# Attention values of two heads in one matmul of 128 columns, and a copy shared by two engines

## The chip, the cores and the metric

The kernel runs on all eight cores of one Trainium2 chip, the same program on each with its own data. A core has a matrix engine (TensorE, PE in the profile; PEld are its weight loads), a vector engine (VectorE, DVE), a scalar engine (ScalarE, ACT), GpSimd (POOL) and a queue that issues DMAs (SyncE, SP). They meet through semaphores. The metric is the time of the slowest core, in microseconds.

## The reference

A cross-attention of 16 heads of 8 channels over 256 tokens comes first, then a stack of six layers on (4, 256, 128) tokens. A layer is a local attention of 16 heads of 64 channels in windows of 32 tokens, where a window sees itself and the window before it, and a gated feed-forward with GELU. What matters here is the middle of a layer's attention:

```python
bk2, bv2 = (look(bk), look(bv))          # keys, values of the window before and of this one
sim = jnp.einsum('bhwie,bhwje->bhwij', bq, bk2) * QK_SCALE
sim = jnp.where(mask, -jnp.finfo(sim.dtype).max, sim)
attn = jax.nn.softmax(sim, -1)
out = jnp.einsum('bhwij,bhwje->bhwie', attn, bv2)
return out.reshape(b, h, n, d)           # then out @ Wo
```

All of it is float32; a float32 matmul of the program stands as two weight loads and two matmuls in the trace.

## The kernel before

A batch of four sequences goes to eight cores, so that each core has one half of a sequence and two windows more, eight windows ("slots") of 32 tokens. A layer is done in groups of windows, named (layer, part): layer 0 has parts 0, 1 and 2, the later ones parts 1 (MIDDLE) and 2 (LAST), 13 groups in all. A group asks for three windows, but (0, 0) for two and (1, 1) for four. Two sets of PSUM banks (`SET`, `ATT`) are used by turns, with two banks shared (`SHARED`), so that two groups are in work at once: while one is in its feed-forward, the next is in its queries, keys and scores.

For each group the stages are: `fill` (L733: queries and keys, then values, from the tokens), `take` and `square` on ScalarE, `cosines` and `rotate` on GpSimd (L562, L571), `sines` (L1259), `square_sums` (L1247) and `unit` (L1268) on VectorE, `turn_qk` (L750: transposes of queries and keys) with `copy_qkT` (L1034), `scores` (L774), softmax with `shift`, `exponents`, `sums` (L1289) and `weigh` (L1297), `turn_probs` (L1303: VectorE's transpose of the probabilities), `values` (L801), `copy_attT` (L1047, ScalarE), `out_project` (L823), `add_x1` (L1318), the norm (L840, L847, L1327, L1331), `gate` and `up` (L859), `gelus` (L1072), `inner` (L1340), `down` (L877) and `new_x` (L1347), which starts the next layer's fill.

Every engine goes through its stages in an order written out by hand: `STARTS` and `WHEN` give each stage of each group a planned time, and `run` sorts each engine's stages by it. An engine takes its instructions in that order and waits where a semaphore is not yet there.

In `values` the 16 heads of a window lie as four quarters of four heads: a quarter `q` has its keys on partitions 32q to 32q + 31 and its result in PSUM bank `banks[q]`, and in it two pairs of heads, an even and an odd one. Before, every head of a pair has a matmul of its own: 32 rows (keys) by 64 columns (channels) of values are the weights, at `tile_position=(WIN * q, HDIM * odd)`, and 32 or 64 columns of turned probabilities move, as a window's keys serve one window of queries or two. Eight such tiles of the array (four row strips, two column halves) are in turn. The result is 2 x 32 x n columns in each of four banks, even heads on partitions 0 to 63, odd ones on 64 to 127, and one copy by ScalarE takes all of it:

```python
mm = nc.tensor.matmul(ps[HDIM * odd:HDIM * odd + HDIM, banks[q], col:col + n_cols],
                      v_row[rows, slot + 1, d:d + HDIM],
                      turned[rows, odd, pair, keys:keys + n_cols], ...,
                      tile_position=(WIN * q, HDIM * odd))
```

`out_project` waits for that copy (`attT_out`), and so does the next user of the shared banks (`wait_users`). After `down` some groups have spacers, matmuls of one column on zeros (`SPACERS`, L881).

Of the kernel before, what the change touches and what calls it, by code (L numbers as in the profile page):

```python
# [252 lines left out]
def build(nc, pack_a, pack_b, pack_w, pack_c, mask, Wqkv, Wo, W1, W2, columns, out):  # L253
    with ExitStack() as stack:
# [6 lines left out]
        def signal(name, stage, per=1):  # L261
            return Signal(sem(name), stage, per)
# [99 lines left out]
        def attT(at):  # L362
            lo, n = 2 * ROW * ASKED[at][0], len(ASKED[at])
            return cos_flat[:, lo:lo + ROW * n]


        ps = stack.enter_context(nc.psum_tensor("ps", [P, 8, 512], F32))
# [52 lines left out]
        weighed, pT_done = signal("weighed", "weigh"), signal("pT_done", "turn_probs")  # L420
        pv_mm, attT_out = signal("pv_mm", "values"), signal("attT_out", "copy_attT")
        y_mm, x1_done = signal("y_mm", "out_project"), signal("x1_done", "add_x1", 2)
# [153 lines left out]
        def _(pe):  # L576
# [202 lines left out]
            def values(at, _):  # L779
# [11 lines left out]
                for pair in range(2):  # L791
                    for slot in range(first - 1, last + 1):
                        lo, hi = max(slot, first) - first, min(slot + 1, last) - first
                        keys = WIN * (2 * (slot - first) + 1) if slot >= first else 0
                        n_cols = WIN * (hi - lo + 1)
                        col = WIN * n * pair + WIN * lo
                        for q in range(QUARTERS):
                            rows = slice(WIN * q, WIN * q + WIN)
                            for odd in range(2):
                                d = HDIM * (2 * pair + odd)  # L800
                                mm = nc.tensor.matmul(ps[HDIM * odd:HDIM * odd + HDIM, banks[q], col:col + n_cols],  # L801
                                                      v_row[rows, slot + 1, d:d + HDIM],
                                                      turned[rows, odd, pair, keys:keys + n_cols],
                                                      start=(pair == 0 and slot < first), stop=True, skip_group_check=True,
                                                      tile_position=(WIN * q, HDIM * odd))
                mm.then_inc(pv_mm.sem, 1)
# [62 lines left out]
            def down(at, _):  # L869
# [10 lines left out]
                for _ in range(SPACERS[at]):  # L880
                    nc.tensor.matmul(ps[0:1, ATT[SET[at]][1], 0:1], still[:, 0:1], still[:, 0:1], start=True, stop=True)  # L881

# [45 lines left out]
        def _(act):  # L928
# [114 lines left out]
            def copy_attT(at, _):  # L1043
                n = len(ASKED[at])
                wait(act, pv_mm, at)
                first = BANKS[SET[at]][0]
                nc.scalar.copy(attT(at).rearrange("p (q r) -> p q r", q=QUARTERS), ps[:, first:first + QUARTERS, 0:2 * WIN * n])\  # L1047
                    .then_inc(attT_out.sem, 1)

# [33 lines left out]
        def _(dve):  # L1083
# [216 lines left out]
            def turn_probs(at, _):  # L1300

                wait(dve, weighed, at)
                nc.vector.transpose(probsT(at), probs(at)).then_inc(pT_done.sem, 1)  # L1303

            def put_x(at, put, ready):

                lo, n = tokens(at)
                put(slice(0, HALF), slice(lo, lo + n)).then_inc(ready.sem, 1)
                put(slice(HALF, P), slice(lo + 1, lo + n + 1)).then_inc(ready.sem, 1)
# [34 lines left out]
            def new_x(at, _):  # L1344
# [5 lines left out]
                if CARRY // WIN - 1 in ASKED[at]:  # L1350
                    carry_over(xs, x_ready.sem, x_ready.after(at), carry_x)

            run({"add_second": add_second, "norm_second": norm_second, "start_second": start_second, "square_sums": square_sums, "sines": sines, "unit": unit, "shift": shift, "sums": sums, "weigh": weigh,
                 "turn_probs": turn_probs, "add_x1": add_x1, "normalise": normalise, "inner": inner,
                 "new_x": new_x})
# [107 lines left out]
```

## Time and profile before

| what | us |
|---|---|
| median of three runs | 303.24 (302.42 to 305.84) |
| the profiled execution | 302.33 |
| its span, on the slowest core (core 6) | 300.6 |
| spans of the other cores | 292.5 to 298.5 |
| TensorE busy on core 6 | 242.7 (81%) |
| VectorE, ScalarE, GpSimd busy | 205.8, 182.2, 135.3 |

Times in the rows count from the span's start on core 6. In a row of the timeline stand the start, the length, the engine, the line, the operation with its output and inputs, the number of records merged and, in brackets, the idle time ahead of it with what ended it. "issue" is a wait for nothing that the profile shows. The granted clock is a share of 2.4 GHz, so 0.50 is 1.2 GHz.

### The profile page before, as it was taken

The numbers are of one execution on the slowest core, as the hardware profiler recorded it, in microseconds if no ns is written. First come the engines' busy times: TensorE is split into PE (matmuls) and PEld (weight loads), VectorE is DVE, ScalarE is ACT, GpSimd is POOL, SyncE is SP. The second block draws the span as 40 slices with busy tenths as digits, with TensorE's granted clock in tenths as the row PEclk, the third lists the DMA queues.
The fourth block names the chain that finished last, engine by engine and source line by source line (L and its number), as shares of the span: only waits on it lengthen the run. The fifth ranks groups of instructions, "written<-read, shape, count | busy, mean of one in ns | idle before, by whom it ended". The sixth has DMA issues, their size and how long they took to land.

```text
span 300.6 us, 11251 instructions; the slowest of 8 cores (292.5 to 300.6 us)
## 1 busy us (share of the span) xinstructions
PE 242.7 (81%) x4876; PEld 152.5 (51%) x4880; DVE 205.8 (68%) x416; ACT 182.2 (61%) x352; POOL 135.3 (45%) x114
## 2 busy tenths in 40 slices
PE   5868977978896986788869797795987988868895
PEld 1635431446863563544646555464454664526763
DVE  1497538986668759587696785953758868587524
ACT  2455536784485686576765766764567675793264
POOL 4330576997017705908439181490451808190000
PEclk9575599998597899997999989996699999995799
DMA  5995000002400211024220502215022000400000
GB/s 141 343 323 187 2 1 2 1 5 88 126 2 4 70 17 63 2 53 161 74 75 9 207 2 74 77 8 206 0 75 76 2 4 2 133 17 2 4 2 13
DMA packets 14096, 19.95 MB, mean 66 GB/s; under 512 B 1696, under 2 KB 10464, under 8 KB 13920
## 3 DMA queue, kind: packets, MB, share of 16 engines
q1 hardware_dynamic: 13760, 19.07, 20.3%
q8 instruction: 39, 0.64, 0.9%
q10 hardware_dynamic: 288, 0.17, 0.2%
q14 instruction: 9, 0.07, 0.1%
HBM read 19.14 MB, written 0.10 MB: 64 GB/s over the span
## 4 chain that ended last, share of the span: by engine, by line
PE 44%; issue 18%; DVE 14%; POOL 13%; ACT 10%; DMA 2%; DVEq 0%; POOLq 0%; ACTq 0%
PE ps L733 9%; POOL by_cos L562 6%; PE ps L823 5%; PE ps L859 5%; PE ps L801 5%; PE ps L750 4%; POOL by_sin L571 4%; PE ps L774 3%; DVE xmax L1143 3%; ACT qkT L1034 2%; PE ps L667 2%; ACT L1076 2%; DMA in_a<-pack_a 2%; PE ps L877 2%; PE ps L766 1%
## 5 line engine op out<-in xcount | busy, mean ns | idle before, releaser
L562 POOL TENSOR_TENSOR by_cos<-raw,rot_cos 128x512 f32<-128x512 f32 x41 | 52.2, 1282 | 105.0 <-ACT raw L995 104.9
L733 PE MATMUL ps<-w_qkv,xs 128*32 128x512 f32 (+1 forms) x656 | 69.6, 540 | 12.7 <-DVE xs L1347 6.8
L571 POOL TENSOR_TENSOR by_sin<-by_sin,by_cos 128x512 f32<-128x512 f32 x41 | 52.0, 1282 | 5.3 <-DVE by_sin L1259 3.5
L995 ACT COPY raw<-ps 128x512 f32<-128x512 f32 x41 | 23.9, 584 | 24.1 <-PE ps L733 24.0
L733 PEld LDWEIGHTS ps<-w_qkv,xs 128*32 128x32 f32 x656 | 18.1, 114 | 38.4 <-issue 22.6
L1259 DVE TENSOR_TENSOR by_sin<-ps,rot_sin 128x512 f32<-128x512 f32 x41 | 27.5, 681 | 10.8 <-ACT raw L995 10.2
L1034 ACT COPY qkT<-ps 128x512 f32<-128x512 f32 x41 | 23.3, 586 | 17.2 <-PE ps L750 17.1
L1268 DVE SCALAR_TENSOR_TENSOR by_sin<-ps,by_sin 128x512 f32<-128x512 f32 x41 | 26.8, 686 | 7.0 <-ACT ps L1024 4.5
L750 PE MATMUL ps<-in_a,by_sin 128*128 128x128 f32 x164 | 26.4, 298 | 6.0 <-DVE by_sin L1268 4.5
L801 PEld LDWEIGHTS ps<-raw,v_row 32*64 32x64 f32 x1664 | 20.7, 150 | 18.5 <-DVE raw L1303 16.6
L801 PE MATMUL ps<-raw,v_row 32*64 32x64 f32 (+1 forms) x1664 | 22.4, 250 | 9.0 <-DVE raw L1303 7.7
L1247 DVE TENSOR_REDUCE ps<-squares 128x8 f32<-128x512 f32 x41 | 26.7, 683 | 0.5 <-ACT squares L1015 0.5
L823 PEld LDWEIGHTS ps<-by_cos,w_o 128*64 128x64 f32 x416 | 20.4, 149 | 11.6 <-issue 11.4
L750 PEld LDWEIGHTS ps<-in_a,by_sin 128*128 128x128 f32 x164 | 19.0, 150 | 14.2 <-DVE by_sin L1268 11.9
L823 PE MATMUL ps<-by_cos,w_o 128*64 128x96 f32 (+2 forms) x416 | 23.3, 266 | 2.9 <-ACT by_cos L1047 2.0
L1015 ACT ACTIVATE squares<-raw 128x512 f32<-128x512 f32 x41 | 24.7, 630 | 0.7
L859 PE MATMUL ps<-ffn_in,w 128*128 128x96 f32 (+2 forms) x156 | 21.6, 292 | 1.0 <-DVE ffn_in L1331 0.9
L859 PEld LDWEIGHTS ps<-ffn_in,w 128*128 128x128 f32 x156 | 19.2, 198 | 4.9 <-DVE ffn_in L1331 3.3
L1278 DVE TENSOR_REDUCE row_max<-ps 128x6 f32<-128x384 f32 (+2 forms) x26 | 14.3, 551 | 8.1 <-PE ps L774 8.0
L541 POOL TENSOR_TENSOR rot_cos<-in_c 128x768 f32<-128x768 f32 (+2 forms) x6 | 12.3, 2051 | 16.5 <-DVE q_grp L1159 16.4
L1327 DVE TENSOR_TENSOR normed<-ps,rstd 128x96 f32<-128x96 f32 (+2 forms) x13 | 3.4, 258 | 23.6 <-ACT rstd L1056 23.5
L774 PE MATMUL ps<-qkT 64*32 64x64 f32 x1248 | 16.4, 232 | 3.4 <-issue 3.4
(125 smaller groups left out, 385.2 us busy)
## 6 DMA issues: line engine op xcount, KB each, us to landing
w_qkv<-Wqkv SPq DMA_DIRECT2D x18, 512.0 KB, 6.3
w_o<-Wo SPq DMA_DIRECT2D x6, 512.0 KB, 3.9
in_c<-pack_c SPq DMA_DIRECT2D x1, 2048.0 KB, 14.6
w<-W SPq DMA_DIRECT2D x6, 341.0 KB, 3.1
w<-W SPq DMA_DIRECT2D x6, 192.0 KB, 4.0
in_w<-pack_w SPq DMA_DIRECT2D x1, 384.0 KB, 8.2
in_a<-pack_a SPq DMA_DIRECT2D x1, 320.0 KB, 5.0
in_w<-pack_w SPq DMA_DIRECT2D x1, 256.0 KB, 7.3
```

The lines of the kernel that those rows point to most:

```text
L562: nc.gpsimd.tensor_tensor(by_cos[:, slot].rearrange("p (k h d) -> p k h d", k=2, d=HDIM), raw[:, slot].rearrange("p (k h d) -> p k h d", k ...
L571: nc.gpsimd.tensor_tensor(by_sin[:, slot], by_sin[:, slot], by_cos[:, slot], ALU.add).then_inc(rot_done.sem, 1)
L733: mm = nc.tensor.matmul(ps[WIN * q:WIN * q + WIN, FILL[n % 2], width * i:width * i + width], xs[:, WIN * slot:WIN * slot + WIN], weights[: ...
L750: mm = nc.tensor.transpose(ps[:, turn_bank(at, part), P * b:P * b + P], by_sin[:, slot, P * b:P * b + P], ident)
L774: mm = nc.tensor.matmul(ps[cols, banks[odd], lo:lo + 2 * WIN], qkT[rows, slot + 1, pair, cols], qkT[rows, slot:slot + 2, 2 + pair, cols], ...
L801: mm = nc.tensor.matmul(ps[HDIM * odd:HDIM * odd + HDIM, banks[q], col:col + n_cols], v_row[rows, slot + 1, d:d + HDIM], turned[rows, odd, ...
L823: mm = nc.tensor.matmul(ps[c:c + HALF, ATT[SET[at]][0], T_Y:T_Y + n], w_o[:, a, c:c + HALF], attT(at)[:, n * a:n * a + n], start=(a == 0), ...
L859: mm = nc.tensor.matmul(ps[0:fs, ATT[SET[at]][up], P * j:P * j + n], w_1[:, f:f + fs], ffn_in[:, SET[at], 0:n], start=True, stop=True)
L1034: nc.scalar.copy(qkT[:, slot + 1], ps[:, turn_bank(at, part), :].rearrange("p (b i) -> p b i", b=4))\
L1247: nc.vector.tensor_reduce(ps[:, ATT[SET[at]][1], col:col + 8], squares[:, n % SQUARES].rearrange("p (h d) -> p h d", d=HDIM), AX.X, ALU.ad ...
L1259: nc.vector.tensor_tensor(in_halves(by_sin[:, slot]), src[:, :, :, ::-1], table.to_broadcast([P, 2, PER_Q, 2, HDIM // 2]), ALU.mult).then_ ...
L1268: nc.vector.scalar_tensor_tensor(by_head, head_rows(ps[:, ATT[SET[at]][1], col:col + 8], HDIM), 1e12, by_head, ALU.min, ALU.mult).then_inc ...
```

## The change

A matmul now takes the values of both heads of a pair as its weights, 32 rows by 128 columns, and the turned probabilities of both heads as its moving columns, 2 x 32 or 2 x 64. Of the 128 partitions by 2 x n columns that come out, the even head's channels with the even head's probabilities and the odd head's with the odd head's are wanted; the other two quarters (one head's values by the other's probabilities) are written and not read. A bank then holds 4 x 32 x n columns. For three windows that is 384, below the columns that the bank keeps for other numbers (`T_NORM2` = 400); for four it would not fit, so `by_pairs` leaves (1, 1) on the old path. The two wanted quarters lie on different partitions and columns, so two copies take them: ScalarE the even heads (64 partitions), VectorE the odd ones. `attT_out` counts two per group. The spacers' output goes to the first bank of the set in place of the second.

```diff
+        def by_pairs(at):
+            return 4 * WIN * len(ASKED[at]) <= T_NORM2
+
+        def of_head(at, odd):
+
+            n, first = len(ASKED[at]), BANKS[SET[at]][0]
+            rows = slice(HDIM * odd, HDIM * odd + HDIM)
+            both = ps[rows, first:first + QUARTERS, 0:4 * WIN * n].rearrange("p q (a o m) -> p q a o m", a=2, o=2)
+            return attT(at)[rows].rearrange("p (q a m) -> p q a m", q=QUARTERS, a=2), both[:, :, :, odd, :]
...
-        pv_mm, attT_out = signal("pv_mm", "values"), signal("attT_out", "copy_attT")
+        pv_mm, attT_out = signal("pv_mm", "values"), signal("attT_out", "copy_attT", 2)
...
                         for q in range(QUARTERS):
                             rows = slice(WIN * q, WIN * q + WIN)
-                            for odd in range(2):
-                                d = HDIM * (2 * pair + odd)
-                                mm = nc.tensor.matmul(ps[HDIM * odd:HDIM * odd + HDIM, banks[q], col:col + n_cols],
-                                                      v_row[rows, slot + 1, d:d + HDIM],
-                                                      turned[rows, odd, pair, keys:keys + n_cols],
-                                                      start=(pair == 0 and slot < first), stop=True, skip_group_check=True,
-                                                      tile_position=(WIN * q, HDIM * odd))
+                            both = ps[:, banks[q], 0:4 * WIN * n].rearrange("p (a o m) -> p a o m", a=2, o=2)
+                            mm = nc.tensor.matmul(both[:, pair, :, WIN * lo:WIN * lo + n_cols],
+                                                  v_row[rows, slot + 1, 2 * HDIM * pair:2 * HDIM * pair + 2 * HDIM],
+                                                  turned[rows, :, pair, keys:keys + n_cols],
+                                                  start=(pair == 0 and slot < first), stop=True, skip_group_check=True,
+                                                  tile_position=(WIN * q, 0))
...
-                    nc.tensor.matmul(ps[0:1, ATT[SET[at]][1], 0:1], still[:, 0:1], still[:, 0:1], start=True, stop=True)
+                    nc.tensor.matmul(ps[0:1, ATT[SET[at]][0], 0:1], still[:, 0:1], still[:, 0:1], start=True, stop=True)
...
                 wait(act, pv_mm, at)
+                if by_pairs(at):
+                    nc.scalar.copy(*of_head(at, 0)).then_inc(attT_out.sem, 1)
+                    return
...
+            def copy_attT(at, _):
+
+                if by_pairs(at):
+                    wait(dve, pv_mm, at)
+                    nc.vector.tensor_copy(*of_head(at, 1)).then_inc(attT_out.sem, 1)
```

On TensorE, the values of group (2, 1) stood in the order of its instructions between two fills (L733) as these rows; a row has the line, the operation, the output and inputs, its shape (partitions by columns) and how often it comes in a row, and names every float32 matmul once:

```order
L733 MATMUL ps<-w_qkv,xs 32x512 x8
L801 MATMUL ps<-raw,v_row 64x32 x8
L801 MATMUL ps<-raw,v_row 64x64 x16
L801 MATMUL ps<-raw,v_row 64x32 x16
L801 MATMUL ps<-raw,v_row 64x64 x16
L801 MATMUL ps<-raw,v_row 64x32 x8
L733 MATMUL ps<-w_qkv,xs 32x512 x4
L823 MATMUL ps<-by_cos,w_o 64x96 x16
```

There they are now half as many, in the same place; the lines of the changed kernel have other numbers:

```order
L743 MATMUL ps<-w_qkv,xs 32x512 x8
L821 MATMUL ps<-raw,v_row 128x2x32 x4
L821 MATMUL ps<-raw,v_row 128x2x64 x8
L821 MATMUL ps<-raw,v_row 128x2x32 x8
L821 MATMUL ps<-raw,v_row 128x2x64 x8
L821 MATMUL ps<-raw,v_row 128x2x32 x4
L743 MATMUL ps<-w_qkv,xs 32x512 x4
L843 MATMUL ps<-by_cos,w_o 64x96 x16
```

Sixty-four matmuls with 64 output partitions are 32 with 128, and nothing else on TensorE has moved. On VectorE, behind the transpose of the probabilities of (2, 1), the sines and sums of squares of (2, 2) stood thus:

```order
L1303 STREAM_TRANSPOSE raw<-raw 128x768
L1259 TENSOR_TENSOR by_sin<-ps,rot_sin 128x512 x2
L1247 TENSOR_REDUCE ps<-squares 128x8 x2
L1259 TENSOR_TENSOR by_sin<-ps,rot_sin 128x512
```

Now the new copy (L1332) stands between the two sums of squares:

```order
L1326 STREAM_TRANSPOSE raw<-raw 128x768
L1282 TENSOR_TENSOR by_sin<-ps,rot_sin 128x512 x2
L1270 TENSOR_REDUCE ps<-squares 128x8
L1332 COPY by_cos<-ps 64x768
L1270 TENSOR_REDUCE ps<-squares 128x8
L1282 TENSOR_TENSOR by_sin<-ps,rot_sin 128x512
```

The second sum and what follows it now come after a copy that waits for the matmuls. In group (3, 2), on the same engine, it stands behind all three sums of squares of the next group, (4, 1), and ahead of `unit` (L1291 in the changed kernel):

```order
L1326 STREAM_TRANSPOSE raw<-raw 128x768
L1282 TENSOR_TENSOR by_sin<-ps,rot_sin 128x512 x2
L1270 TENSOR_REDUCE ps<-squares 128x8 x3
L1332 COPY by_cos<-ps 64x768
L1291 SCALAR_TENSOR_TENSOR by_sin<-ps,by_sin 128x512 x3
```

Before, the sums and `unit` followed each other there. ScalarE's order is as it was; its copies have 64 partitions in place of 128 in the twelve groups.

## Rows read from the trace of the kernel before

**Rows 1.** Cores: span and mean granted clock.

```profile
core 6: 300.6 us, clock 0.881
```

**Rows 2.** The page's fourth part: the chain that ended last, by engine, by line.

```profile
PE 44%; issue 18%; DVE 14%; POOL 13%; ACT 10%; DMA 2%; DVEq 0%; POOLq 0%; ACTq 0%
PE ps L733 9%; POOL by_cos L562 6%; PE ps L823 5%; PE ps L859 5%; PE ps L801 5%; PE ps L750 4%; POOL by_sin L571 4%; PE ps L774 3%; DVE xmax L1143 3%; ACT qkT L1034 2%; PE ps L667 2%; ACT L1076 2%; DMA in_a<-pack_a 2%; PE ps L877 2%; PE ps L766 1%
```

**Rows 3.** The same chain in order of time: start, length, what.

```profile
250.61 1.54 PE ps L801 x98
252.15 1.00 PE ps L733 x8
```

**Rows 4.** Timeline of core 6, group (2, 1).

```profile
156.89 1.54 PE L801 MATMUL ps<-raw,v_row 32*64 32x32 f32 x128 [1.32 <-DVE raw L1303]
...
157.93 1.26 DVE L1247 TENSOR_REDUCE ps<-squares 128x8 f32<-128x512 f32 x2
...
158.37 1.06 PE L733 MATMUL ps<-w_qkv,xs 128*32 128x512 f32 x8
158.47 0.80 ACT L1047 COPY by_cos<-ps 128x768 f32<-128x768 f32 x1 [1.21 <-PE ps L801]
...
159.41 1.82 PE L823 MATMUL ps<-by_cos,w_o 128*64 128x96 f32 x32
...
160.11 0.69 DVE L1259 TENSOR_TENSOR by_sin<-ps,rot_sin 128x512 f32<-128x512 f32 x1 [0.92 <-ACT raw L995]
```

**Rows 5.** Timeline of TensorE: transposes, scores and gate with up.

```profile
163.12 1.09 PE L750 MATMUL ps<-in_a,by_sin 128*128 128x128 f32 x8
...
166.28 1.17 PE L774 MATMUL ps<-qkT 64*32 64x64 f32 x96
...
167.38 1.46 PE L859 MATMUL ps<-ffn_in,w 128*128 128x96 f32 x12
...
180.11 0.66 PE L750 MATMUL ps<-in_a,by_sin 128*128 128x128 f32 x4 [0.23 <-DVE by_sin L1268]
...
206.19 2.66 PE L859 MATMUL ps<-ffn_in,w 128*128 128x96 f32 x12
```

**Rows 6.** Timeline of TensorE: cross-attention scores, 32 rows by 128 columns.

```profile
20.52 0.79 PE L627 MATMUL ps<-k_grp,q_grp 32*128 32x256 f32 x4
...
25.05 0.81 PE L627 MATMUL ps<-k_grp,q_grp 32*128 32x256 f32 x8
```

**Rows 7.** Stretches of core 6: length, busy by engine (PE first), clock, DMA.

```profile
94.25:96.40 2.15, 2.15 (x132) 2.09 (x136) 2.15 (x4) 0.06 (x1) 0.96 (x1) 0.50 0.00 0
206.19:208.85 2.66, 2.66 (x14) 2.40 (x12) 1.11 (x2) 1.12 (x4) 0.00 (x0) 0.50 0.56 226
276.20:279.61 3.41, 2.19 (x133) 2.02 (x130) 2.65 (x5) 1.04 (x2) 0.00 (x0) 0.81 0.00 0
```

**Rows 8.** Timeline of core 6: groups (0, 0) and (3, 2).

```profile
64.80 1.18 PE L801 MATMUL ps<-raw,v_row 32*64 32x32 f32 x96
...
66.56 0.56 DVE L1280 TENSOR_TENSOR raw<-ps,row_max 128x384 f32<-128x384 f32 x1
...
216.38 1.54 PE L801 MATMUL ps<-raw,v_row 32*64 32x32 f32 x128
...
217.81 1.87 DVE L1247 TENSOR_REDUCE ps<-squares 128x8 f32<-128x512 f32 x3
```

**Rows 9.** Timeline of TensorE: records ahead of which it waited for nothing shown.

```profile
205.83 0.43 PE L774 MATMUL ps<-qkT 64*32 64x64 f32 x5 [2.85 <-issue]
...
278.85 0.76 PE L801 MATMUL ps<-raw,v_row 32*64 32x32 f32 x50 [1.22 <-issue]
```

**Rows 10.** The page's third part: a DMA queue's packets, MB, share.

```profile
q8 instruction: 39, 0.64, 0.9%
```

**Rows 11.** Groups of VectorE by line and shape: busy, mean ns, idle before.

```profile
L1303 DVE STREAM_TRANSPOSE raw<-raw 128x768 f32<-128x768 f32 x11 | 10.7, 975 | 0.2
L1297 DVE TENSOR_TENSOR raw<-raw,ps 128x768 f32<-128x768 f32 x11 | 10.5, 954 | 0.4
```

More of the change, by code:

```diff
@@ L796, in values @@
                         col = WIN * n * pair + WIN * lo
+                        if not by_pairs(at):
+                            for q in range(QUARTERS):
+                                rows = slice(WIN * q, WIN * q + WIN)
+                                for odd in range(2):
+                                    d = HDIM * (2 * pair + odd)
+                                    mm = nc.tensor.matmul(ps[HDIM * odd:HDIM * odd + HDIM, banks[q], col:col + n_cols],
+                                                          v_row[rows, slot + 1, d:d + HDIM],
+                                                          turned[rows, odd, pair, keys:keys + n_cols],
+                                                          start=(pair == 0 and slot < first), stop=True, skip_group_check=True,
+                                                          tile_position=(WIN * q, HDIM * odd))
+                            continue
                         for q in range(QUARTERS):
                             rows = slice(WIN * q, WIN * q + WIN)
-                            for odd in range(2):
-                                d = HDIM * (2 * pair + odd)
-                                mm = nc.tensor.matmul(ps[HDIM * odd:HDIM * odd + HDIM, banks[q], col:col + n_cols],
-                                                      v_row[rows, slot + 1, d:d + HDIM],
-                                                      turned[rows, odd, pair, keys:keys + n_cols],
-                                                      start=(pair == 0 and slot < first), stop=True, skip_group_check=True,
-                                                      tile_position=(WIN * q, HDIM * odd))
+                            both = ps[:, banks[q], 0:4 * WIN * n].rearrange("p (a o m) -> p a o m", a=2, o=2)
+                            mm = nc.tensor.matmul(both[:, pair, :, WIN * lo:WIN * lo + n_cols],
+                                                  v_row[rows, slot + 1, 2 * HDIM * pair:2 * HDIM * pair + 2 * HDIM],
+                                                  turned[rows, :, pair, keys:keys + n_cols],
+                                                  start=(pair == 0 and slot < first), stop=True, skip_group_check=True,
+                                                  tile_position=(WIN * q, 0))
                 mm.then_inc(pv_mm.sem, 1)
@@ L1045, in copy_attT @@
                 wait(act, pv_mm, at)
+                if by_pairs(at):
+                    nc.scalar.copy(*of_head(at, 0)).then_inc(attT_out.sem, 1)
+                    return
                 first = BANKS[SET[at]][0]
                 nc.scalar.copy(attT(at).rearrange("p (q r) -> p q r", q=QUARTERS), ps[:, first:first + QUARTERS, 0:2 * WIN * n])\
-                    .then_inc(attT_out.sem, 1)
+                    .then_inc(attT_out.sem, 2)
             def deviation(at, _):
@@ L1353, in _ @@
             run({"add_second": add_second, "norm_second": norm_second, "start_second": start_second, "square_sums": square_sums, "sines": sines, "unit": unit, "shift": shift, "sums": sums, "weigh": weigh,
-                 "turn_probs": turn_probs, "add_x1": add_x1, "normalise": normalise, "inner": inner,
+                 "turn_probs": turn_probs, "copy_attT": copy_attT, "add_x1": add_x1, "normalise": normalise, "inner": inner,
                  "new_x": new_x})
```

## The prediction

> **What bounds the kernel now.** I read the cores first. The time is that of the slowest core, core 6, at a mean clock of 0.881 [rows 1]. Then the page: on the chain that ended last TensorE has the largest share, 44%, with 5% for L801, the probabilities times values [rows 2]. Then the chain in order of time, where one sees how a group ends: L801 (1.54 us), and after it the next group's fill at L733 [rows 3]. The timeline of group (2, 1) shows what hangs on L801: it starts when VectorE's transpose has ended, is 1.54 us long for 128 recorded matmuls (64 in the program; each float32 one is two records), and two things follow its end: the fill, which TensorE takes in order, at 158.37, and ScalarE's copy at 158.47, which takes 0.80 and releases L823 at 159.41 [rows 4]. The copied queries of that fill go through GpSimd and VectorE to the scores of the next group, the copied attention through L823 to the feed-forward. Both chains of a half layer pass L801, so a longer L801 moves both.
>
> **What the matmuls cost after the change.** Twelve of the thirteen groups take the new path; (1, 1), with four windows, keeps the old one. In eleven of them 128 records become 64, in (0, 0) 96 become 48. The question is what sets 1.54 us. Two answers are open.
>
> By the pace of records: the scores, 96 records whose loads have 32 columns, take 1.17 us, so 12.2 ns each; L801, whose loads have 64, takes 12.0 ns each [rows 4, 5]. The pace does not follow the load's width, so at full clock it looks like a cost per instruction. Half as many records would then take about 0.77 us, with the last one's tail about 0.9.
>
> By the weight loads: the transposes at L750 take 1.09 us for eight and 0.66 for four, so a further matmul with 128 columns moving costs 0.108 us in one strip of the array, and what the four have beyond that, 0.23, is the last one's tail. At L859 twelve records with 96 columns moving, loading 8 x 128 + 4 x 85 = 1364 columns, take 1.46 us; with a tail of 0.24, 1.22/1364 = 0.89 ns per loaded column, 0.114 us for 128 [rows 5]. The new stage has 16 loads of 128 columns in each of its four row strips, and their matmuls move 64 or 128 columns. The cross-attention's 32x128 matmuls show that row strips work beside each other: eight records on four strips take 0.81 us, four records on two take 0.79 [rows 6]. So strips are free, but within a strip it is 16 x 0.108 to 0.114, 1.73 to 1.82, and the tail: 1.97 to 2.06 us. I take 2.00. In the old form one strip held two column halves that loaded beside each other, which the new form gives up: the instructions halve and each strip's load time doubles.
>
> The Trainium skill, "TensorE: Matmul & The Clock Gate", section "LDWEIGHTS (loading the stationary operand)", says that a load is paid by its columns and that one of 32 rows costs what one of 128 rows costs, columns divided by 1.2 GHz. By that, 16 loads are an estimated 1.71 us, and it speaks against this change; the trace has the pace for 128 rows in float32 (0.114 us), and for 32 rows only the cross-attention's rows above, whose tiles the program types float32r.
>
> I take the loads as the limit, since they are measured at the width that matters. The bounds per stage are -0.64 (0.9) and +0.52 (2.06). The taken value is +0.46 at full clock. At half clock the old stage is 2.15 us and L859 takes 2.66 [rows 5, 7]: by the same working (2.66 - 0.3) / 1364 x 2048 + 0.3 = 3.84, with 0.3 assumed for the tail there; by proportion to 2.00 it is less, and I take 3.75, so +1.6.
>
> The sum over core 6: eight groups at full or nearly full clock at +0.46 make 3.7; (0, 1) and (0, 2), both at half clock before (2.15 us [rows 7] stands for the two), 3.2; (0, 0) has four rounds fewer, 2.00 - 4 x 0.108 = 1.57 against 1.18 [rows 8], 0.4. Group (5, 1) is another matter: its 3.41 us [rows 7] hold a gap of 1.22 us in which TensorE waits for nothing the profile shows [rows 9]. It lies amid the densest stretch of records, as does one of 2.85 us amid the scores at 205.83 [rows 9], and instructions come in blocks by a queue of their own, 39 with 0.64 MB [rows 10]. With 752 matmuls and as many loads fewer the blocks end elsewhere. The new stage spreads 64 matmuls over 2.0 us where the old one put 128 into 1.54, so I expect no gap in it: about 2.2 us, as the clock is lower for a part of it, -1.2. Together **+6.1**. For the gap at 205.83, in a stage the change doesn't touch, I count nothing, as it may move to other scores.
>
> **What the copies cost.** ScalarE's copy has half the partitions but the same 768 elements in each, so it stays at 0.80. VectorE's has no row before. Its nearest is L1297, 768 elements per partition in 0.954 us [rows 11]; the bounds are 0.80, as on ScalarE, and 0.975, as the transpose of that size [rows 11]. I take 0.95. L823 now waits for both, so it starts 0.15 later wherever VectorE is free when L801 ends. In group (2, 1) it is: the second sum of squares, which ran until 159.19 [rows 4], now stands behind the copy. The copy starts at about 158.95, ends at 159.9; behind it are that sum (0.68), the sines of the third window, which began at 160.11 when ScalarE had copied the fill [rows 4] and now begin some 0.46 later, and its sum. The first is done by 160.6, so little more is late there. Nine groups are of this kind: 9 x 0.15 = 1.4. In (0, 0) the copy stands behind two maxima and subtractions; the last ends at 67.12 [rows 8], the copy of 512 elements at about 67.8, while L801, longer by 0.4, ends at 66.4 and ScalarE's shorter copy at about 67.0: +0.8. In (3, 2) it stands behind all three sums of squares, which end at 219.68 [rows 8], so it ends at 220.63. ScalarE's would end at 219.22 (217.92, 0.46 later, and 0.84): +1.4. In (5, 1) it stands ahead of the row sums of (5, 2), and the earlier end of L801 covers that. Together **+3.6**, if all of it is on the path.
>
> The moved target of the spacer matmuls costs nothing: as many, of the same one column. The semaphore counts two per copy; the stages that reuse the banks wait for both halves but come microseconds later.
>
> **The sum.** 6.1 + 3.6 = 9.7. Not all is on the path: in (3, 2) and (0, 0) only the feed-forward's chain is late by the copy, and in some groups L823 waits for fills anyway. I take 0.8 of it, **+7.8**. The profiled execution took 302.33 (span 300.6 and 1.7 around it); 302.33 + 7.8 = 310.1. The median shown is 303.24, 0.9 above that execution; I go half of the way, 310.5. With the low ends (copies at 0.80, which leaves 1.3 or so of theirs, and half of it all on the path) it is 302.33 + 3.7 = 306; with all of it, 2.06 us a stage and later stretches at half clock, 302.33 + 9.7 + 0.7 + 3 = 316. That is this case's own range.
>
> **Rivals.**
> 1. *The pace of records decides, and it is faster.* A stage takes 0.9 in place of 1.54: eleven times -0.64 (-0.3 in (0, 0)) is -7; the VectorE copies give 3 back: 298. For it speaks the equal pace of scores and L801. Against it L859's rows: records far apart, paced by their loads. It decides from 16 loads in one strip taking under 1.3 us, 0.08 each; at 0.108 it is lost. The Trainium skill, "TensorEngine Tiling (Array Packing)", section "Instruction Overhead", has about 60 cycles for each matmul, which at 2.4 GHz is an estimated 3.2 us for the old stage and 1.6 for the new one; the trace disagrees with the first (1.54). Chance 0.12.
> 2. *No change within 1%*, which is about what a measurement of this kernel tells from none. The stages grow, but the gap of 2.85 us at 205.83 goes as well, and only six tenths of the matmuls' part and half of the copies' count: 3.7 + 1.8 - 2.85 = +2.6, 305. For it: fewer blocks of instructions to come, and the slowest core is one with such a long gap. Against it: the scores, at 12.2 ns a record, remain as dense as they were. Chance 0.18.
> 3. *VectorE becomes the bound.* The copies stand in its order and hold up the sums of squares, which gate the norms, and the sines, which free the fill's banks. If all of 12 x 0.95 = 11 us is on the path: 302.33 + 6.1 + 11 = 319. Against it: VectorE is idle for 0.92 us before the third window's sines in (2, 1) [rows 4]. Chance 0.12.
> That the change doesn't do what it says is excluded but for (1, 1): the records are to be 64 by 12 groups.
>
> **Chances.** The forecast has 0.58, the rivals 0.12, 0.18 and 0.12. Faster by over 1% (under 300.2): 0.12. Within 1%: 0.17 (rival 2, less its upper edge, and a little of the forecast's low end). Slower by over 1% (over 306.3): 0.71. The range, 302 to 317, leaves out rival 1 and most of rival 3; 306 to 316 is the forecast's own.
>
> **What would show it.** L801's successor at full clock: 1.9 to 2.1 us for 64 records, its weight loads of one strip 0.11 us apart. At about 0.9 us the first step is wrong, and the time with it. VectorE's copy: 0.95 us. L823 some 0.6 us later after the transpose in (2, 1), and 1.9 later in (3, 2). In (5, 1) no gap within the stage, and 33 blocks of instructions in place of 39. If the stages grow as said but the time does not, the chain did not run through them, and the sum's share of 0.8 is wrong.

## The result, and the profile after

The changed kernel takes **314.19 us** (median of 4 runs, 312.30 to 315.06) against 302.83 for the kernel before on the same chip; the ratio is 1.0367, 95% interval 1.0283 to 1.0450. It is slower, by 11.4 us, and inside the range given (302 to 317), but 3.7 us above the time predicted. In some executions of a program on eight cores one die runs at a lower granted clock and the time is some per cent longer; the medians of the experiments below, and all ratios, leave these out.

The cores, which answer to [rows 1]; the slowest is now core 0:

```profile
core 0: 313.3 us, clock 0.890
core 6: 307.7 us, clock 0.900
```

The mean of the eight spans went from 295.7 to 307.2 us, 11.5 more, so the loss is in all cores. The page's fourth part, the chain that ended last by engine and by line, and its instruction queue, answer to [rows 2] and [rows 10]:

```profile
PE 53%; DVE 23%; issue 9%; ACT 7%; POOL 4%; DMA 2%; POOLq 1%; DVEq 0%; ACTq 0%
PE ps L743 13%; PE ps L821 8%; PE ps L879 6%; PE ps L843 6%; PE ps L760 5%; PE ps L784 3%; ACT qkT L1054 3%; DVE xmax L1166 3%; DVE by_cos L1332 2%; DMA in_a<-pack_a 2%; POOL by_cos L572 2%; PE ps L677 2%; DVE raw L1326 2%; DVE raw L1320 2%
...
q8 instruction: 33, 0.54, 0.7%
```

The probabilities times values, now L821, have 8% of the chain in place of 5%, and VectorE's new copy, L1332, is on it with 2%. (Line numbers behind L364 are some 10 to 30 higher than before.) Group (2, 1) on core 6 as a timeline, the same stretch as [rows 4]; in brackets is the engine's idle time ahead of the row and what ended it:

```profile
163.96 1.88 PEld L821 LDWEIGHTS ps<-raw,v_row 32*128 32x128 f32 x64 [2.23 <-DVE raw L1326]
163.96 2.01 PE L821 MATMUL ps<-raw,v_row 32*128 32x64 f32 x64 [1.32 <-DVE raw L1326]
165.00 0.68 DVE L1270 TENSOR_REDUCE ps<-squares 128x8 f32<-128x512 f32 x1
165.90 1.06 PE L743 MATMUL ps<-w_qkv,xs 128*32 128x512 f32 x8
166.04 0.79 ACT L1067 COPY by_cos<-ps 64x768 f32<-64x768 f32 x1 [1.71 <-PE ps L821]
166.04 0.96 DVE L1332 COPY by_cos<-ps 64x768 f32<-64x768 f32 x1 [0.36 <-PE ps L821]
167.15 1.54 PE L843 MATMUL ps<-by_cos,w_o 128*64 128x96 f32 x32 [0.18 <-DVE by_cos L1332]
```

Half the records, 64, take 2.01 us where 128 took 1.54. The loads of the stage take 1.88 of that; in each row strip they start 0.11 us apart. Both copies start when L821 ends, ScalarE's is done at 166.83, VectorE's at 167.00, and the projection L843 is released by VectorE's.

What nobody had on the list is in a group that the change leaves alone, (1, 1). Its timeline on core 1:

```profile
120.57 1.21 PE L812 MATMUL ps<-raw,v_row 32*64 32x32 f32 x96
123.35 1.14 PE L812 MATMUL ps<-raw,v_row 32*64 32x64 f32 x64 [1.58 <-issue]
```

What the DMA queues did there, from 120.5 to 122.0 (the digits are the busy share in 40 slices of 0.0375 us, a packet counted at its start; then the queue's packets, MB and share):

```profile
DMA  0009000000000000000000000000000000000000
...
q8 instruction: 1, 0.02, 5.4%
```

TensorE stands still for 1.58 us in the middle of the stage, waiting for no semaphore. One packet of 16 KB, on the instruction queue, starts at 120.64, when TensorE is at about the 14th record of a block of 256; by the trace's packets it lasts 1.30 us, and 1.4 us after it has landed the engine goes on. Counted from the program's start, every such standstill of over 0.9 us amid the values, the scores and the feed-forward, in either kernel and [rows 9] included, lies ahead of record 186 or 187 of some 256. The Trainium skill, "Advanced Engine Details and Errata", section "Sequencer and Instruction Queues" (ISA Cache), says that a line of the instruction cache has 16 KB, which are 256 instructions; the trace agrees in the packet (0.54 MB in 33 packets) and in the distance of 256 records.

By group, means over the eight cores, worked out from each core's timeline (the stage is from the first to the last record of the values; the copy from there to the first record of the projection):

| group | stage before, after | copy and wait before, after |
|---|---|---|
| (0, 0) | 1.18, 1.57 | 0.78, 1.62 |
| (0, 1) | 2.04, 3.69 | 1.07, 1.17 |
| (0, 2) | 1.71, 2.45 | 3.27, 2.72 |
| (1, 1), unchanged path | 1.86, 3.58 | 2.03, 1.27 |
| (2, 1) | 1.57, 2.26 | 0.98, 1.19 |
| (3, 2) | 1.54, 2.01 | 1.02, 2.57 |
| (5, 1) | 3.37, 3.04 | 1.11, 1.23 |
| all thirteen, change | +8.3 | +2.25 |

8.3 and 2.25 make 10.5 of the 11.5; the rest lies between the groups.

### The profile page after: what moved, and what is told of

Its sections match the earlier page's. It is cut to its first block, busy times and chain, and to the rows that moved or that the text cites. A ratio compares the mean times of both kernels' runs of the same rounds, so it can differ in the third digit from the quotient of the medians.

```text
span 313.3 us, 9760 instructions; the slowest of 8 cores (303.7 to 313.3 us)
## 1 busy us (share of the span) xinstructions
PE 249.2 (80%) x4124; PEld 160.3 (51%) x4128; DVE 217.5 (69%) x428; ACT 182.1 (58%) x352; POOL 135.1 (43%) x114
## 4 chain that ended last, share of the span: by engine, by line
PE 53%; DVE 23%; issue 9%; ACT 7%; POOL 4%; DMA 2%; POOLq 1%; DVEq 0%; ACTq 0%
PE ps L743 13%; PE ps L821 8%; PE ps L879 6%; PE ps L843 6%; PE ps L760 5%; PE ps L784 3%; ACT qkT L1054 3%; DVE xmax L1166 3%; DVE by_cos L1332 2%; DMA in_a<-pack_a 2%; POOL by_cos L572 2%; PE ps L677 2%; DVE raw L1326 2%; DVE raw L1320 2%; DVE row_sum L1312 2%
## 5 line engine op out<-in xcount | busy, mean ns | idle before, releaser
L743 PE MATMUL ps<-w_qkv,xs 128*32 128x512 f32 (+1 forms) x656 | 68.7, 531 | 13.7 <-issue 6.5
L821 PEld LDWEIGHTS ps<-raw,v_row 32*128 32x128 f32 x752 | 26.4, 216 | 16.8 <-DVE raw L1326 16.4
L821 PE MATMUL ps<-raw,v_row 32*128 32x64 f32 (+1 forms) x752 | 28.4, 304 | 8.2 <-DVE raw L1326 8.2
L1291 DVE SCALAR_TENSOR_TENSOR by_sin<-ps,by_sin 128x512 f32<-128x512 f32 x41 | 26.7, 686 | 4.5 <-POOL by_sin L581 2.4
L843 PE MATMUL ps<-by_cos,w_o 128*64 128x96 f32 (+2 forms) x416 | 23.9, 276 | 6.1 <-DVE by_cos L1332 5.4
L843 PEld LDWEIGHTS ps<-by_cos,w_o 128*64 128x64 f32 x416 | 21.5, 157 | 13.7 <-issue 13.6
L1067 ACT COPY by_cos<-ps 64x768 f32<-64x768 f32 (+1 forms) x12 | 9.3, 773 | 20.9 <-PE ps L821 20.9
```

The lines of the kernel that those rows point to most:

```text
L743: mm = nc.tensor.matmul(ps[WIN * q:WIN * q + WIN, FILL[n % 2], width * i:width * i + width], xs[:, WIN * slot:WIN * slot + WIN], weights[: ...
L821: mm = nc.tensor.matmul(both[:, pair, :, WIN * lo:WIN * lo + n_cols], v_row[rows, slot + 1, 2 * HDIM * pair:2 * HDIM * pair + 2 * HDIM], t ...
L843: mm = nc.tensor.matmul(ps[c:c + HALF, ATT[SET[at]][0], T_Y:T_Y + n], w_o[:, a, c:c + HALF], attT(at)[:, n * a:n * a + n], start=(a == 0), ...
L1291: nc.vector.scalar_tensor_tensor(by_head, head_rows(ps[:, ATT[SET[at]][1], col:col + 8], HDIM), 1e12, by_head, ALU.min, ALU.mult).then_inc ...
```

## The experiments

The theory: the stage is paced by its weight loads, the copies add what the table shows, and the blocks of instructions end in other places. The rivals: VectorE's added work is the loss; the moving columns or a fixed time per record pace the stage; the stall in (1, 1) belongs to what that group computes. In the table "stalls" is the time that TensorE stood at the 185th to 187th of 256 records for over 0.45 us within a line, counted from the start of one record to the start of the next, and "clock" the mean granted clock, both over the eight cores of the profiled run.

| run | median us | ratio to before, 95% | stalls us | clock |
|---|---|---|---|---|
| before | 302.83 | | 5.4 | 0.909 |
| changed | 314.19 | 1.0367 (1.0283, 1.0450) | 6.0 | 0.903 |
| e1_matmul_only | 307.69 (two runs) | 1.0210 (1.0058, 1.0361) | - | - |
| e2_copy_only | 309.61 | 1.0265 (1.0158, 1.0371) | 6.0 | 0.893 |
| e3_half_moving | 319.82 (one run) | | 5.1 | 0.871 |
| e4_half_load | 304.18 (one run) | | 7.3 | 0.926 |
| e5_shift64 | 303.88 | 1.0071 (1.0020, 1.0121) | 0.4 | 0.916 |
| e6_before_shift162 | 311.80 | 1.0294 (1.0224, 1.0364) | 14.5 | 0.887 |
| e7_early_copy | 314.58 | 1.0387 (1.0316, 1.0458) | 6.2 | 0.899 |
| e8_split_columns | 301.79 | 0.9972 (0.9924, 1.0019) | 6.0 | 0.907 |
| e9_before_shift220 | 307.17 | 1.0163 (1.0116, 1.0209) | 8.8 | 0.894 |
| e10_shift64_early | 308.65 | 1.0185 (1.0133, 1.0238) | 0.4 | 0.908 |
| e11_matmul_only_shift64 | 303.86 | 1.0054 (1.0022, 1.0086) | 0.4 | 0.901 |
| e12_split_shift220 | 307.74 | 1.0197 (1.0144, 1.0251) | 8.4 | 0.905 |

A ratio is that of runs beside each other on one chip, so it need not equal the quotient of two rows.

**What paces the stage: e3 and e4.**

```diff
 e3
-  matmul(both[:, pair, :, lo...], v_row[rows, slot + 1, 128 columns], turned[rows, :, pair, keys...])
+  matmul(both[:, pair, 0, lo...], v_row[rows, slot + 1, 128 columns], turned[rows, 0, pair, keys...])
 e4
+  matmul(both[0:HDIM, pair, :, lo...], v_row[rows, slot + 1, 64 columns], turned[rows, :, pair, keys...])
```

In e3 both copies take the even heads' columns. In e4 VectorE sets the odd half to zero (0.70 us) at the place of its copy (0.96 us).

> The weights keep 128 columns, but only the even head's probabilities move through them (32 or 64 columns in place of 64 or 128), so the odd heads' values are left out. Theory (the loads set the stage's length): the stages at full clock stay at 1.9 to 2.05 us. Rival (the moving columns set it): 1.1 to 1.3 us. Rival (a fixed time per record): 2.0 us.

> Both heads' probabilities move, but the weights are the even head's 64 columns alone; the odd half of the result is set to zero by VectorE in place of its copy. Theory (the loads set the stage's length): a stage at full clock of 1.2 to 1.6 us. Rival (the moving columns set it) and rival (a fixed time per record, 64 of them as now): 2.0 us, as now.

The stage of a middle group at full clock, timeline of core 1, first of e3:

```profile
188.89 1.99 PE L821 MATMUL ps<-raw,v_row 32*128 32x32 f32 x64
```

The same of e4:

```profile
178.40 1.57 PE L821 MATMUL ps<-raw,v_row 32*64 32x64 f32 x64
```

Half the moving columns leave 2.01 us at 1.99; half the loaded columns bring it to 1.57, with the same 64 records. So neither the moving columns nor a time per record set the length of the changed stage: the loads do. At 64 loaded columns something else begins to bind (1.57 is not half), which these runs don't name. e4 also bears on the time. It has the changed kernel's records, so that its blocks end at the same records, its waits between stage and projection are as long (20.9 us summed over the groups, 20.8 in the changed kernel), and its stalls are no shorter; its stages are 6.1 us shorter in sum, and its time is 304.2, 1.0% above the 301.2 of the kernel before beside it, where the changed kernel is 3.7% above. So most of the loss goes with the width of the loads, as far as one run shows it. e3's time is a surprise: with less for TensorE to do in each stage it is 5.6 us above the changed kernel, and its granted clock is the lowest of all runs (0.871); in e4, whose stages are shorter, the clock is the highest (0.926). Why e3 is so slow is open, and it is one run.

**The parts alone: e1 and e2.**

```diff
 e1: of_head
-            rows = slice(HDIM * odd, HDIM * odd + HDIM)
+            rows = slice(0, P)
 e1: VectorE's copy_attT
-                if by_pairs(at): ... nc.vector.tensor_copy(*of_head(at, 1))
+                return
 e2: values
-                        if not by_pairs(at):
+                        if True:
 e2: of_head
+            return attT(at)[rows]..., ps[rows, first:first + QUARTERS, 0:2 * WIN * n]
```

> Leaves out the odd heads' own copy: ScalarE copies all 128 partitions from the even head's columns as one instruction, as before the change, and VectorE copies nothing. Theory (the longer matmul stages are the most of the loss, the split copy some 2 us of it): stages stay at 2.0 us, the stall of 1.5 to 1.8 us in group (1,1) stays, and the time is 311 to 313 us. Rival (VectorE's added work is the loss): 303 to 306 us.

> The old matmuls and the old layout in PSUM; only the copy is split, partitions 0 to 63 by ScalarE and 64 to 127 by VectorE, at the places of the change. Theory: stages at 1.54 us, the group (1,1) at 1.86 us, and a loss of 1.5 to 4 us: 304.5 to 307 us. Rival (VectorE's added work is the loss): 311 to 314 us. Rival (the copies are hidden): 302 to 304 us.

e1 came out at 306.4 and 309.0, between the theory's 311 to 313 and the rival's 303 to 306, and by its ratio 0.6 to 3.6% above the kernel before: a loss is left without VectorE's copies, but this run doesn't tell how much of the whole it is. e2 missed as well: 309.6, between the theory's 304.5 to 307 and the first rival's 311 to 314. Its stages are the old ones (1.54 us at full clock, (1, 1) 1.86), and its waits for the copies grew by more than the changed kernel's (there +2.25 in sum): +1.9 in (3, 2), +1.2 in (0, 0), 0.1 to 0.35 in most others, together some 4.9. The rest lies between stages, as in this stretch of core 1, given for e2 (length, busy time by engine, granted clock, DMA):

```profile
187.00:197.00 10.00, 8.14 (x159) 5.40 (x142) 5.54 (x14) 4.54 (x8) 0.00 (x0) 0.63 0.21 58
```

and for the kernel before, with as many records:

```profile
181.00:191.00 10.00, 7.03 (x161) 3.98 (x142) 7.45 (x17) 6.53 (x12) 1.88 (x2) 1.00 0.20 57
```

This stretch, which ran at full clock before, ran largely at half. What stands ahead of the half clock is no copy but the end of a block, at the last of the scores of (3, 1). Timeline of core 1, first of e2:

```profile
186.78 1.15 PE L783 MATMUL ps<-qkT 64*32 64x64 f32 x95
189.62 0.26 PE L783 MATMUL ps<-qkT 64*32 64x64 f32 x1 [1.68 <-issue]
189.81 2.67 PE L878 MATMUL ps<-ffn_in,w 128*128 128x96 f32 x12
```

The same in the kernel before:

```profile
183.19 0.21 PE L774 MATMUL ps<-qkT 64*32 64x64 f32 x1 [1.37 <-issue]
183.33 1.46 PE L859 MATMUL ps<-ffn_in,w 128*128 128x96 f32 x12
```

TensorE stood for 1.68 us where it had stood for 1.37, and went on at half clock. In e2 four more cores, with stalls of 1.68 to 2.23 us there, had a mean clock of 0.50 to 0.72 in the 6 us behind; the other three, with 0.81 to 1.41 us, stayed at full clock. So a part of e2's loss lies behind the stalls and not in the copies' waits; the runs don't split it. Alone, the two parts are worth 2.1% (0.6 to 3.6) and 2.65% (1.6 to 3.7); together 3.67%. With such intervals it can't be told whether they add.

**Where blocks of instructions end: e5, e6, e9.** All three put matmuls of one column on zeros ahead of the program, while the first loads are on their way; each is two records, so that all later records move on by 64, 162 or 220.

```diff
+            for _ in range(32):          # e5 (changed kernel); e6: 81, e9: 110 (kernel before)
+                nc.tensor.matmul(ps[0:1, 0, 0:1], still[:, 0:1], still[:, 0:1], start=True, stop=True)
```

> The changed kernel with 32 more matmuls of one column on zeros ahead of the program (64 records of TensorE), while the first loads are still on their way. Theory (TensorE's instructions come in blocks of 256, and where the engine runs through one faster than the next arrives it stands still, at the records 186 or 187 of each 256): the stall of 1.5 to 1.8 us goes from the values of group (1,1), which take 1.8 to 2.0 us again, and scores of other groups (counted without the added records, around 2427 and 4475) get stalls of 1.1 to 1.7 us in its place; the time stays within 2 us of 314. Rival (the stall belongs to what group (1,1) computes or waits for): its values stay at 3.4 to 3.7 us.

> The kernel before, with 81 such matmuls (162 records) ahead of the program. Theory (stalls at the block ends, wherever these fall): in most groups a block now ends within the values' 128 to 160 records, so that five or more of the thirteen value stages get a stall of 1 to 1.6 us, and the kernel before becomes 4 to 9 us slower, 307 to 312 us, by nothing but the place of its blocks. Rival (the place of the blocks costs nothing): 302 to 304 us.

> The kernel before with 110 matmuls of one column (220 records) ahead of the program: by the distances between its dense stretches, the place where block ends cost least. Theory (the kernel before also carries stalls, 5.4 us of them per core as it stands, and the true cost of the change is only seen with both kernels at a place without): 1 to 4 us of stalls, and 298.5 to 302 us. Rival (the kernel before stands at a good place already, and the change with 64 records added is no slower at equal stalls): 302.5 to 304.5 us.

e5, the values of group (1, 1) and of the scores on core 1, where a block now ends:

```profile
110.98 1.47 PE L786 MATMUL ps<-qkT 64*32 64x64 f32 x127
112.61 0.21 PE L786 MATMUL ps<-qkT 64*32 64x64 f32 x1 [0.16 <-issue]
...
121.64 1.86 PE L814 MATMUL ps<-raw,v_row 32*64 32x32 f32 x160
```

The stall is gone from (1, 1): 1.86 us in one piece. It came back at the scores as named (record 2427 of the program, 2491 with the added ones), but as 0.16 to 0.8 us, and the one expected at 4475 did not come. So stalls fell from 6.0 to 0.4 us, and the time from 314.2 to 303.9, where I had expected it to stay within 2 us. The same computation, with 32 idle matmuls more, is 9 to 10 us faster, and only 0.7% slower than before (0.2 to 1.2%). The added matmuls by themselves don't speed a kernel up: e6 and e9 have more of them and are slower. The timeline of e6 on core 1, group (0, 1):

```profile
76.38 1.77 PE L803 MATMUL ps<-raw,v_row 32*64 32x32 f32 x105
82.10 0.65 PE L803 MATMUL ps<-raw,v_row 32*64 32x64 f32 x23 [3.95 <-issue]
```

The stretch of that stall, in the columns of [rows 7]:

```profile
77.84:82.10 4.26, 0.31 (x20) 0.12 (x6) 1.53 (x3) 0.66 (x1) 0.00 (x0) 0.50 0.52 208
```

TensorE stands for 3.95 us, in other cores for 2.5 to 5.2, while weights are being loaded (DMA engines 52% busy, 208 GB/s): the packet of instructions started only at 79.59, when the engine had been standing for 1.4 us. Five of the thirteen value stages are 0.9 to 4.6 us longer on the mean of the cores ((0, 1), (1, 1), (1, 2), (2, 2), (3, 2)), as the theory had it, and the kernel before, unchanged in what it computes, is 2.9% slower. e9 was to find a better place for the kernel before and missed: 307.2, with stalls of 8.8. It set a block's end into the scores of group (2, 2), again amid a weight load. Its timeline on core 1:

```profile
166.04 1.10 PE L776 MATMUL ps<-qkT 64*32 64x64 f32 x89
172.06 0.44 PE L776 MATMUL ps<-qkT 64*32 64x64 f32 x7 [4.91 <-issue]
```

The stretch of the stall, with the DMA engines 69% busy:

```profile
166.90:172.10 5.20, 0.29 (x28) 0.14 (x16) 0.00 (x0) 0.52 (x1) 0.00 (x0) 0.67 0.69 185
```

The distances between records, by which I chose the place, don't tell where a packet has to wait behind weights.

**VectorE's place for the copy: e7 and e10.** In (3, 2) and (0, 0) the copy stood behind other work of VectorE.

```diff
+    "copy_odd": [[20.3], ..., [23.0], ...],     # (0, 0) and (3, 2); the other eleven as copy_attT
-    "turn_probs": turn_probs, "copy_attT": copy_attT, "add_x1": ...      # VectorE's stages
+    "turn_probs": turn_probs, "copy_odd": copy_attT, "add_x1": ...
```

> The changed kernel with VectorE's copy at a place of its own in two groups: ahead of the three sums of squares in (3,2), ahead of the second half of the next group's shift in (0,0). Theory (there the copy waits for VectorE): the wait between the end of the values and the projection falls from 2.6 to 1.2 us in (3,2) and from 1.6 to about 1.0 us in (0,0), and the time falls by 1 to 3 us, to 311 to 313 us. Rival (what stood ahead of the copy becomes late instead): no change, 313.5 to 315 us.

> The changed kernel with 64 added records and with VectorE's copy at its earlier place in (3,2) and (0,0). Theory (the two waits of the copy are on the path, 0.7 and 1.4 us, and were eaten by stalls and half clock in the run with the early copy alone): 301 to 303 us against 303.9 with the 64 records alone. Rival (the slack behind the copy takes it up in any placing): 303.5 to 305 us.

The waits fell as expected, from 2.57 to 1.18 us in (3, 2) and from 1.62 to 0.91 in (0, 0), and the time did not: 314.6 for e7, and for e10 even 1.1% more than e5 by the two ratios. The rival held, and more than that. The timeline of VectorE and TensorE, core 1, after the transpose of (3, 2), which ends at 215.03 in e5:

```profile
216.59 1.87 DVE L1272 TENSOR_REDUCE ps<-squares 128x8 f32<-128x512 f32 x3
218.49 0.96 DVE L1334 COPY by_cos<-ps 64x768 f32<-64x768 f32 x1
219.48 1.97 DVE L1293 SCALAR_TENSOR_TENSOR by_sin<-ps,by_sin 128x512 f32<-128x512 f32 x3
219.59 1.54 PE L845 MATMUL ps<-by_cos,w_o 128*64 128x96 f32 x32 [1.35 <-DVE by_cos L1334]
...
224.23 1.17 PE L786 MATMUL ps<-qkT 64*32 64x64 f32 x96
```

The same in e10, where it ends at 215.54:

```profile
217.83 0.96 DVE L1336 COPY by_cos<-ps 64x768 f32<-64x768 f32 x1 [0.65 <-PE ps L825]
218.71 1.86 DVE L1274 TENSOR_REDUCE ps<-squares 128x8 f32<-128x512 f32 x3
218.94 1.54 PE L847 MATMUL ps<-by_cos,w_o 128*64 128x96 f32 x32 [0.17 <-DVE by_cos L1336]
221.13 1.89 DVE L1295 SCALAR_TENSOR_TENSOR by_sin<-ps,by_sin 128x512 f32<-128x512 f32 x3 [0.56 <-ACT ps L1048]
221.88 1.25 PE L764 MATMUL ps<-in_a,by_sin 128*128 128x128 f32 x8 [1.40 <-DVE by_sin L1295]
...
226.15 1.50 PE L788 MATMUL ps<-qkT 64*32 64x64 f32 x96
```

Against the transpose's end the projection begins 1.16 sooner (3.40 in place of 4.56), and the next group's scores 1.41 later (10.61 in place of 9.20). In e5 the copy stands where VectorE would wait for ScalarE's inverse norms of the next group; moved ahead of the sums of squares it delays them, VectorE then waits 0.56 for the norms, and the transposes 1.40 for VectorE. So the copy's late place costs the feed-forward 1.2 us and spares the next group's scores 1.4. On the mean of the eight cores the projection begins 1.3 us sooner and the scores 1.1 us later, so this group alone doesn't make the difference between the runs. e10 moved the copy of (0, 0) too, and the runs don't separate the two places.

**What is left without stalls: e11, and a split by columns: e8, e12.** e11 is e1 with the 64 records of e5. e8 and e12 have the old matmuls; each engine copies two of the four banks over all partitions, VectorE at the early place.

```diff
 e8, e12: of_head
-            rows = slice(HDIM * odd, HDIM * odd + HDIM)
+            two = slice(2 * odd, 2 * odd + 2)
+            return attT(at)...[:, two], ps[:, first + 2 * odd:first + 2 * odd + 2, 0:2 * WIN * n]
```

> The run with the matmuls alone (one copy by ScalarE of the even heads' columns, the odd heads' own left out), with 64 added records. Theory (without stalls the longer matmul stages are worth 4 us or so and the split copy 2 to 3 us): stalls under 1 us, 300.5 to 302.5 us. Rival (the copies cost nothing once the stalls are gone): 303.5 to 304.5 us.

> The old matmuls and the old layout; the copy is split by columns in place of partitions: ScalarE two of the four banks, VectorE the other two, all 128 partitions and half the elements each, with VectorE's place as in the run with the early copy. Theory (a copy's time goes by the elements of a partition, so only a split by columns shortens it): copies of 0.4 to 0.6 us in place of 0.79 and 0.96, the projection 0.1 to 0.3 us sooner in the groups where the copy is waited for, and 300 to 303.5 us, at or under the kernel before. Rival (a second engine in the path costs more than a shorter copy gives, as in the copy-only run): 305 to 309 us.

> The old matmuls with the copy split by columns between ScalarE and VectorE, and 220 added records. Theory (both gains hold together): at or up to 1.5 us under the kernel before with the 220 records, 297 to 301 us, and so under both kernels. Rival (the split by columns gives nothing): the same time as the kernel before with 220 records.

e11, without VectorE's copies, is not measurably faster than e5 with them: 1.0054 (1.0022 to 1.0086) against 1.0071 (1.0020 to 1.0121). The expected 2 to 3 us for the copies aren't there, and the rival held. Its granted clock is lower than e5's (0.901 against 0.916), so that a smaller cost of the copies may be hidden in it. In e8 the copies are as short as expected, by its timeline of core 1:

```profile
157.19 0.48 ACT L1068 COPY by_cos<-ps 128x384 f32<-128x384 f32 x1
157.24 0.55 DVE L1333 COPY by_cos<-ps 128x384 f32<-128x384 f32 x1
```

Against 0.79 and 0.96 for all 768 elements of half the partitions, this shows that a copy is paid by the elements in a partition. But the projection starts only 0.05 to 0.25 us sooner in most groups, and the time is the same as before, 0.9972 (0.9924 to 1.0019). e12 missed with e9: its blocks end in the same scores, its stalls are 8.4 us. No run was measurably faster than the kernel before.

## Why the prediction was right, and where it was not

- **The matmul stage at full clock: right.** 2.00 foreseen, 2.01 measured, 1.57 in (0, 0) as stated, and by the cause given: e3 and e4 show that the loads pace it. Rival 1, pace per record, fails by e4: 64 records take 1.57 or 2.01 by the width of their loads.
- **At half clock: right in size.** 3.75 foreseen, 3.69 measured in (0, 1). (0, 2) began at full clock in seven of eight cores, so its part was +0.74 and not +1.6.
- **The stage (5, 1): the gap went as foreseen, its gain did not come.** Four of the eight cores, core 6 among them, ran the stage at half clock, without a gap; the timeline of core 6:

```profile
282.13 3.69 PE L821 MATMUL ps<-raw,v_row 32*128 32x64 f32 x64
```

  Three more, at full clock, took 2.46, with 0.15 us of the gap left ahead of their last two loads. The mean fell by 0.33 us where -1.2 was counted.
- **Nothing counted for groups the change doesn't touch: wrong.** (1, 1) grew by 1.72 us. That blocks would end elsewhere was in the text, as a gain in (5, 1) and as nothing for the scores; that one would end amid the values of (1, 1) was not counted out. It could have been: counted in records, the 187th of a block of 256 lies within them. With this and (5, 1) the stages made +8.3 and not +6.1. e5 shows the cause of the stall.
- **The copies: single sizes right, the sum too high.** VectorE's copy takes 0.96 (0.95 foreseen); the wait grew by 0.84 in (0, 0) (0.8), 1.55 in (3, 2) (1.4), and by 0.1 to 0.2 in seven of the nine groups for which 0.15 was taken. But in (0, 2), (1, 1) and (1, 2) the projection waits for something else, and the longer stage used up 0.54, 0.76 and 0.05 of that wait: +2.25 in place of +3.6. The projection began 0.7 us later after the transpose in (2, 1) on core 6 (0.6 foreseen) and 1.85 later in (3, 2) on the mean (1.9).
- **The share of 0.8: wrong here, and no constant.** 9.7 was summed and 7.8 taken. Longer stages and waits made 10.5 us, and the spans grew by 11.5, so the prediction took too little. But that each of these 10.5 us was on the path isn't shown: in e5 stages and waits are 9.1 us longer in sum than before, and the mean span is only some 3 us longer than the kernel before had beside it; in e11 they are 7.7 us longer, and the span some 2. A part of that may be the 5 us of stalls which the kernel before has and these two lack. A standstill can also be followed by half clock, which the sum has nowhere: behind the one in (1, 1) the mean granted clock of the next 6 us was 0.72 in seven of the changed kernel's eight cores, where it had been 1.00 in the 6 us ahead.
- **The number: near in part by luck.** (1, 1) and (5, 1) came out above their terms, (0, 2) and the copies below, and the share took off 1.9. And the same stages and copies with 64 records more take 303.9, below the forecast's own 306 to 316. So where the blocks end weighs about as much as the change, and the sum counts it in (5, 1) alone, with -1.2.
- **The rivals.** No change: e5 gets there, but by moving the blocks; the gap of 2.85 us at 205.83 [rows 9] did go, and others of 0.9 to 2 us came at L784 and L897. VectorE as the bound: not borne out. The time stayed below its 319; e4, which keeps an instruction of VectorE at that place, is at 304.2 (one run); and e11 without VectorE's copies is not measurably faster than e5 with them. e1 alone would leave it open, and e2 shows that the split copy isn't free at every place of the blocks.

What stays open: what the change costs between two kernels that are both free of stalls. Both compared here carry about as much (5.4 and 6.0 us), so the 3.7% is not made by the stalls' sum; but the changed kernel got rid of its stalls with 64 records, and a place for the kernel before without them was not found. Nor is e5's gain split to the end: 5.6 us of stalls went, and the mean span fell by 7.5; that the rest is the higher granted clock is only argued. How the 3.7% divides between the loads and the copies is measured no closer than by e1, e2 and the one run of e4.

## What to carry to other kernels

Packing two heads into one matmul halves the instructions but pays when instructions are what the stage waits for; here it waited for its loads, and the old form, with two column halves of the array loading beside each other, got through the same columns in 1.54 us in place of 2.01. Before one believes a difference of a few per cent between two programs with thousands of matmuls, move all of them by some dozen records and time again: here that alone made 9 us. A wait on the path is not yet a gain when it is removed: look at what the moved instruction pushes back on its own engine.

## What had not been expected of the hardware

- TensorE's instructions arrive in packets of 16 KB, one for 256 records. Where the engine reaches record 186 or 187 of a block before the next packet is there, it stands, mostly for 0.5 to 2 us, for 2.85 in [rows 9], and for 2.5 to 5.2 us in e6 and e9 where weights are being loaded at the time. It goes on some 1.4 to 1.5 us after the packet has landed. Behind many of the longer standstills the granted clock fell (0.72 in place of 1.00 behind the one in (1, 1)).
- Less work for TensorE in the same stages (e3, half the moving columns) went with a lower granted clock (0.871 against 0.903) and a longer time, 319.8 against 314.2 us, in one run; that the one made the other isn't shown.
- Two early copies on VectorE were no better than late ones, and without stalls worse (e10): an instruction that seems to be in the way can fill a wait that its engine has anyway (0.56 us for the norms).
